# Second attention: row maxima moved by six small DMAs, products two steps at a time, three and three PSUM areas

### Which function is being tuned?

```python
b, c, n = 2, 32, 48 * 48                      # n = 2304 positions
q, k, v = conv(x, Wq, bq), conv(x, Wk, bk), conv(x, Wv, bv)   # each [b, c, n]
scores = jnp.einsum('bci,bcj->bij', q, k)
attn = jax.nn.softmax(scores, axis=-1)
out = jnp.einsum('bcj,bij->bci', v, attn)
```

### What does the change do?

The two rows of maxima are no longer made by TensorE and ScalarE: SyncE issues six DMAs for each chunk, each moving 128 numbers from a column over partitions to 128 numbers of one row. `max_parts` has one instruction fewer. `weighted_sums` is called every second step and does two steps' products. `scores` uses three PSUM areas in place of four, and the units use three in place of two (two until the projections are done). The units go one and four to a step in turn, in the order one, scores, three, scores, one. `ex` has 18 areas in place of 12 and `es` 4 in place of 2; VectorE adds exponentials only in the last chunk.

```diff
--- before.py
+++ after.py
@@ -64,16 +64,16 @@
 GROUP = 3
 STEPS = JT // GROUP
 NK = NCH * B * STEPS
-SUM_DVE = 5
-EX = 12
-O_LAG = 2
+EX = 18
+ES = 4
+O_LAG = 3
 UNITS = 15
 
 
-UNITS_AT, UNITS_AHEAD = [2, 2, 3, 3, 2, 3], 5
-PARTS_AT, ROW_AT = 4, 5
-
-COPY_AT, TOQ_AT, BACK_AT = 1, 3, 4
+UNITS_AT, UNITS_AHEAD = [1, 4, 1, 4, 1, 4], 5
+PARTS_AT = 4
+
+COPY_AT, TOQ_AT, BACK_AT = 9, 3, 4
 MAXU = [(0, 512), (512, 512), (1024, 512), (1536, 512), (2048, 256)]
 
 
@@ -200,7 +200,7 @@
         assert o <= o_u + 4 * 7 * N
         o = o_p
         ex = put("ex", [P, EX, CH], F32, o); o += 4 * EX * CH
-        es = put("es", [P, 2, CH], F32, o); o += 8 * CH
+        es = put("es", [P, ES, CH], F32, o); o += 4 * ES * CH
         fin = put("fin", [P, CH], F32, o); o += 4 * CH
         onorm = put("onorm", [P, IT, C], F32, o); o += 4 * IT * C
         res = put("res", [B * C, 2, CH], F32, o); o += 8 * CH
@@ -234,8 +234,7 @@
         rz = small[:, 100:118]
         mx = small[:, 120:150].rearrange("p (k t u) -> p k t u", k=2, t=IT)
         mrow = small[:, 152:158].rearrange("p (k t) -> p k t", k=2)
-        mhl = small[:, 160:172].rearrange("p (k t j) -> p k t j", k=2, t=IT)
-        mhr = small[:, 176:182].rearrange("p (k t) -> p k t", k=2)
+        mhl = small[:, 160:172].rearrange("p (k j t) -> p k j t", k=2, t=IT)
         rz2 = small[:, 186:189]
         bd6 = small[0:B * C, 184:185]
 
@@ -248,7 +247,7 @@
             "row_part", "row_sum",
             "tr_mm", "tr_copied", "col_part", "col_sum", "pv_mm", "pv_copied", "fin_mm", "x1_ready",
             "gn1_ready", "rstd1_ready", "g1_ready", "g1_high", "g1_low", "xbv_ready", "proj_mm", "proj_hi", "proj_rest", "proj_done",
-            "v_mm", "v_copied", "a_mm", "a_max", "m_parts", "m_mm", "m_row", "s_mm", "s_exp", "ex_sum", "ex_sum_dve", "o_mm", "o_copied",
+            "v_mm", "v_copied", "a_mm", "a_max", "m_parts", "m_row", "s_mm", "s_exp", "ex_sum", "ex_sum_dve", "o_mm", "o_copied",
             "ot_mm", "ot_norm", "o_back", "o_done", "out_done0", "out_done1", "dve", "pool"]}
 
         block = ctx.enter_context(nc.Block())
@@ -328,9 +327,22 @@
                         sp.dma_start(prob[WL:P, gi % 2, 0, 1:HS + 1], src[0:P - WL]).then_inc(S[f"halo_lo{gi % 2}"], 16)
                 if gi == 1:
                     more_match_rows(1)
+            def maxima_to_rows(n):
+
+                b, c = divmod(n, NCH)
+                sp.wait_ge(S["m_parts"], n + 1)
+                for j in range(2):
+                    for t in range(IT):
+                        sp.dma_start(qst[b][96 + j:97 + j, CH * c + P * t:CH * c + P * t + P].bitcast(F32),
+                                     mhl[:, n % 2, j, t:t + 1]).then_inc(S["m_row"], 16)
+
+            maxima_to_rows(0)
+            maxima_to_rows(1)
             for b in range(B):
                 for c in range(NCH):
                     n = NCH * b + c
+                    if n + 2 < NCH * B:
+                        maxima_to_rows(n + 2)
                     sp.wait_ge(S["o_done"], n + 1)
                     sp.dma_start(out_d[b].rearrange("c h w -> c (h w)")[:, CH * c:CH * c + CH],
                                  res[C * b:C * b + C, n % 2]).then_inc(S[f"out_done{n % 2}"], 16)
@@ -439,10 +451,10 @@
                 if sum_on_dve(step):
                     continue
                 k = GROUP * step
-                if step >= 2:
-                    pool.wait_ge(S["o_mm"], step - 1)
+                if step >= ES:
+                    pool.wait_ge(S["o_mm"], (step - ES) // 2 + 1)
                 pool.wait_ge(S["s_exp"], k + 2)
-                v = es[:, step % 2]
+                v = es[:, step % ES]
                 own(nc.gpsimd.tensor_tensor(v, ex[:, k % EX], ex[:, (k + 1) % EX], ALU.add))
                 own.wait()
                 pool.wait_ge(S["s_exp"], k + 3)
@@ -677,20 +689,12 @@
                 b, c = divmod(n, NCH)
                 t, u = divmod(i, 5)
                 k = 15 * n + i
-                if k >= 2:
-                    pe.wait_ge(S["a_max"], k - 1)
-                q0 = CH * c + P * t
-                mm(ps[:, k % 2, 0:MAXU[u][1]], qst[b][0:96, q0:q0 + P], kst[b][0:96, MAXU[u][0]:MAXU[u][0] + MAXU[u][1]],
+                if k == UNITS + UNITS_AHEAD:
+                    pe.wait_ge(S["proj_done"], 2 * NCH * B)
+                if last_unit_in_bank(k) >= 0:
+                    pe.wait_ge(S["a_max"], last_unit_in_bank(k) + 1)
+                mm(ps[:, unit_bank(k), 0:MAXU[u][1]], qst[b][0:96, CH * c + P * t:CH * c + P * t + P], kst[b][0:96, MAXU[u][0]:MAXU[u][0] + MAXU[u][1]],
                    start=True, stop=True).then_inc(S["a_mm"], 1)
-
-            def max_row(n):
-
-                pe.wait_ge(S["m_parts"], n + 1)
-                if n:
-                    pe.wait_ge(S["m_row"], n)
-                for t in range(IT):
-                    last = mm(ps[96:98, 2, P * t:P * t + P], mhl[:, n % 2, t], wt("ident"), start=True, stop=True)
-                last.then_inc(S["m_mm"], 1)
 
             def sums_to_queries(n):
 
@@ -715,55 +719,54 @@
                 b, c = divmod(n, NCH)
                 k = JT * n + j
                 if j == 0:
-                    pe.wait_ge(S["m_row"], n + 1)
+                    pe.wait_ge(S["m_row"], 32 * IT * (n + 1))
                 if k == 0:
                     pe.wait_ge(S["proj_done"], 2 * NCH * B)
-                if k >= 4:
-                    pe.wait_ge(S["s_exp"], k - 3)
-                mm(ps[:, 3 + k % 4, 0:CH], kst[b][:, P * j:P * j + P], qst[b][:, CH * c:CH * c + CH],
+                if k >= 3:
+                    pe.wait_ge(S["s_exp"], k - 2)
+                mm(ps[:, 4 + k % 3, 0:CH], kst[b][:, P * j:P * j + P], qst[b][:, CH * c:CH * c + CH],
                    start=True, stop=True).then_inc(S["s_mm"], 1)
 
             def weighted_sums(k):
 
                 n, s = divmod(k, STEPS)
-                pe.wait_ge(S["s_exp"], GROUP * (k + 1))
-                on_dve = sum(sum_on_dve(i) for i in range(k + 1))
-                if sum_on_dve(k):
+                pe.wait_ge(S["s_exp"], GROUP * (k + 2))
+                on_dve = sum(sum_on_dve(i) for i in range(k + 2))
+                if on_dve:
                     pe.wait_ge(S["ex_sum_dve"], on_dve)
-                else:
-                    pe.wait_ge(S["ex_sum"], k + 1 - on_dve)
+                pe.wait_ge(S["ex_sum"], k + 2 - on_dve)
                 if k == 0:
                     pe.wait_ge(S["v_copied"], 3)
                 if s == 0 and n:
                     pe.wait_ge(S["o_copied"], n)
-                for f in range(GROUP):
-                    mm(ps[32 * f:32 * f + 32, 7, 0:CH], vst[n // NCH][:, GROUP * s + f], ex[:, (GROUP * k + f) % EX],
-                       start=(s == 0), stop=(s == STEPS - 1))
-                mm(ps[96:128, 7, 0:CH], wt("ones")[:, 0:C], es[:, k % 2], start=(s == 0),
-                   stop=(s == STEPS - 1)).then_inc(S["o_mm"], 1)
+                for h in range(2):
+                    for f in range(GROUP):
+                        mm(ps[32 * f:32 * f + 32, 7, 0:CH], vst[n // NCH][:, GROUP * (s + h) + f],
+                           ex[:, (GROUP * (k + h) + f) % EX], start=(s + h == 0), stop=(s + h == STEPS - 1))
+                    last = mm(ps[96:128, 7, 0:CH], wt("ones")[:, 0:C], es[:, (k + h) % ES], start=(s + h == 0),
+                              stop=(s + h == STEPS - 1))
+                last.then_inc(S["o_mm"], 1)
 
             for n in range(-1, NCH * B + 1):
                 for s in range(STEPS):
                     units = [divmod(u, UNITS) for u in unit_range(n, s)]
-                    if s == ROW_AT and n + 1 < NCH * B:
-                        max_row(n + 1)
-                    if units:
-                        max_scores(*units[0])
+                    first = units[:-3] if n < 0 or len(units) > 3 else []
+                    for unit in first:
+                        max_scores(*unit)
                     if n < 0:
                         for m in second_projections(s):
                             project(m)
                     if 0 <= n < NCH * B:
                         for f in range(GROUP):
                             scores(n, GROUP * s + f)
-                    for unit in units[1:2]:
+                    for unit in units[len(first):]:
                         max_scores(*unit)
                     if n < 0:
                         for m in second_projections(s - 1) if s else []:
                             subtract_high(m)
-                    if 0 <= STEPS * n + s - O_LAG < NK:
-                        weighted_sums(STEPS * n + s - O_LAG)
-                    for unit in units[2:]:
-                        max_scores(*unit)
+                    k = STEPS * n + s - O_LAG
+                    if k % 2 and 0 < k < NK:
+                        weighted_sums(k - 1)
                     if n < 0 and s == 0:
                         values(16)
                         values(17)
@@ -790,7 +793,7 @@
 
             def sums_copy(n):
 
```

(46 more changed lines are left out.)

### What did one profiled run look like?

The page is one execution under the profiler, slowest core; times in us unless marked ns, Lnnn a source line. Parts: engine busy times, 40 slices in busy tenths (PEclk is TensorE's granted clock), DMA queues, the critical chain, the costliest instruction groups (busy, mean ns, idle before and its releaser), DMA issues.

```text
span 423.6 us, 7269 instructions
## 1 busy us (share of the span) xinstructions
PE 376.9 (89%) x2480; PEld 269.1 (64%) x2480; DVE 320.8 (76%) x581; ACT 265.1 (63%) x606; POOL 232.3 (55%) x223
## 2 busy tenths in 40 slices
PE   3799996898999998776899899999999999999995
PEld 3687985798978898753566544554554555455442
DVE  4659349988889888786766656888988888898832
ACT  2565567798977898853465835556555555655572
POOL 3162557666765556543200165686677668667851
PEclk9699999999999999999986959999999999999998
DMA  4003410551010101000000000000000000000000
GB/s 139 0 2 39 75 49 1 96 67 49 2 50 2 50 0 51 2 0 0 2 0 0 2 0 2 7 2 5 6 5 2 7 5 2 5 6 5 2 5 11
DMA packets 3444, 7.95 MB, mean 19 GB/s; under 512 B 784, under 2 KB 1424, under 8 KB 3248
## 3 DMA queue, kind: packets, MB, share of 16 engines
q1 hardware_dynamic: 3264, 7.35, 8.2%
q10 hardware_dynamic: 144, 0.14, 0.1%
HBM read 1.47 MB, written 0.59 MB: 5 GB/s over the span
## 4 chain that ended last, share of the span: by engine, by line
PE 56%; DVE 20%; ACT 8%; POOL 7%; issue 6%; DMA 1%; SPq 0%; ACTq 0%; DVEq 0%; POOLq 0%
PE ps L740 11%; PE ps L683 11%; PE ps L723 7%; PE ps L620 4%; PE ps L582 4%; POOL rsum L427 3%; PE ps L607 3%; POOL prob L402 3%; DVE es L1249 3%; ACT yt L899 3%; DVE small L1228 3%; PE ps L594 2%; DVE yb L1137 2%; DVE small L1160 2%; PE ps L710 2%
## 5 line engine op out<-in xcount | busy, mean ns | idle before, releaser
L1228 DVE TENSOR_REDUCE small<-ps 128x1 f32<-128x512 f32 (+1 forms) x180 | 109.7, 633 | 36.2 <-PE ps L683 35.7
L984 ACT ACTIVATE ex<-ps 128x384 f32<-128x384 f32 x216 | 91.4, 494 | 61.3 <-PE ps L723 61.1
L446 POOL TENSOR_TENSOR es<-ex 128x384 f32<-128x384 f32 x58 | 60.3, 1040 | 83.1 <-PE ps L742 49.1
L683 PE MATMUL ps<-kst,qst 96*128 96x512 f32 (+1 forms) x180 | 76.6, 450 | 1.6 <-DVE small L1228 1.3
L427 POOL TENSOR_TENSOR rsum<-rsum,prob 128x576 f32<-128x576 f32 x36 | 50.3, 1397 | 35.6 <-DVE rsum L1182 35.6
L740 PE MATMUL ps<-ex,vst 128*32 128x384 f32 x432 | 62.9, 512 | 7.7 <-DVE es L1249 7.4
L683 PEld LDWEIGHTS ps<-kst,qst 96*128 96x128 f32 x180 | 34.3, 201 | 44.8 <-DVE small L1228 30.4
L449 POOL TENSOR_TENSOR es<-es,ex 128x384 f32<-128x384 f32 x58 | 60.2, 1039 | 4.5
L742 PE MATMUL ps<-es,wts 128*32 128x384 f32 x144 | 61.9, 513 | 0.0
L723 PE MATMUL ps<-qst,kst 98*128 98x384 f32 x216 | 52.5, 352 | 1.8 <-ACT qst L973 1.8
L607 PE MATMUL ps<-yb,gt 120*128 120x120 f32 (+2 forms) x360 | 47.7, 279 | 1.8 <-ACT gt L833 1.4
(11 more groups left out here) (149 smaller groups left out, 593.8 us busy)
## 6 DMA issues: line engine op xcount, KB each, us to landing
prob<-prob SPq DMA_DIRECT2D x12, 252.0 KB, 2.8
mrest<-mst SPq DMA_DIRECT2D x6, 144.0 KB, 5.7
mst<-mst SPq DMA_DIRECT2D x4, 192.0 KB, 4.6
x<-in_x SPq DMA_DIRECT2D x2, 288.0 KB, 4.4
out<-res SPq DMA_DIRECT2D x12, 48.0 KB, 1.5
wts<-in_w SPq DMA_DIRECT2D x1, 512.0 KB, 5.5
wh<-wl SPq DMA_DIRECT2D x4, 108.0 KB, 3.3
wrst<-wl SPq DMA_DIRECT2D x6, 36.0 KB, 2.7
```

What stands on the lines that cost most here:

```text
L446: own(nc.gpsimd.tensor_tensor(v, ex[:, k % EX], ex[:, (k + 1) % EX], ALU.add))
L683: mm(ps[:, k % 2, 0:MAXU[u][1]], qst[b][0:96, q0:q0 + P], kst[b][0:96, MAXU[u][0]:MAXU[u][0] + MAXU[u][1]], start=True, stop=True).then_in ...
L984: A(ex[:, k % EX], ps[:, 3 + k % 4, 0:CH], ACT.Exp).then_inc(S["s_exp"], 1)
L1228: V.reduce_max(mx[:, n % 2, t, u:u + 1], ps[:, k % 2, 0:MAXU[u][1]], AX.X).then_inc(S["a_max"], 1)
```

### What were the times without the change?

| what | value |
| --- | --- |
| median of 3 runs | 424.75 us (419.8 to 425.32) |
| profiled execution, its own time | 425.41 us |
| its span in the trace | 423.6 us |
| PE busy | 376.9 us, 89% |
| VectorE (DVE) busy | 320.8 us, 76% |
| ScalarE (ACT) busy | 265.1 us, 63% |
| GpSimd (POOL) busy | 232.3 us, 55% |
| 320 to 350 us of the span: PE, DVE, ACT, POOL busy | 28.13, 25.63, 17.18, 21.21 us |
| granted TensorE clock, mean of the span | 0.959 |

### What happened to the run time?

Change in run time: +10.4%.

The changed kernel takes 467.58 us (465.67 to 467.89, four runs), the kernel before 423.71 us beside it: a ratio of 1.104, 95% interval 1.096 to 1.113. It is slower by about 44 us.

What follows compares the result with a forecast made beforehand. The prediction took the PE queue to set the pace in the second attention, a chunk taking about 14.5 us. From 424.75 us it took 11 for the lighter queue and added 16 for row waits: 430 us, range 413 to 446.

Steps and rivals of the forecast that it cites:

- the DMAs would be late: At each chunk start of the second attention: rows of maxima land after TensorE wants them, PE waiting about 1.5 us.
- the wait at 1.5 us for each chunk: PE's wait for the row DMAs at chunk starts in the second attention; over eleven chunks 16 us added.
- 4.5 us of DMAs: Six row DMAs in a row on the SP queue, per chunk: about 5 x 0.5 + 2 us.
- 3 us that TensorE still has to do: Expected time in the new order between the parts of the maxima and the next chunk's first scores: about 3 us.
- The 1.5 us for a small transfer: DMA on the SP queue: a small transfer takes 1.5 us or more from issue to landing.
- the 2 us put into the sum: Last part of the six row DMAs' time, added to five issues of 0.5 us each.
- 11 us off for the new order: PE queue of the second attention: net about 1.0 us less per chunk, over eleven chunks 11 us.
- 0.25 us three times a chunk: Added on PE: TensorE waits for exponentials, with three score areas and only three units between two batches of scores.
- 0.2 us for each of three turns: Saved on PE: three of six turns per chunk from score matmuls to products and back, 0.6 us.
- The matmuls that turned the maxima: Six matmuls per chunk taken off the PE queue in the second attention, about 0.5 us.
- The other side that the forecast named: Shorter issues or sooner parts bring rows in time at chunk starts: about 412 us; faster by over 2% had chance 0.17.

### Why was the prediction wrong?

The main cause of the measured 44 us is the path of the row maxima. Six small DMAs one behind another take 5.2 us from the maxima to the rows, TensorE needs the rows 2.4 us after the maxima, and each of eleven chunks so has an idle TensorE of 2.9 us on average, behind which the clock falls to its lower level for several us. With the same DMAs two steps earlier the kernel took 418.67 us, and with the rows made by TensorE and ScalarE again 422.8 us. With the six DMAs put into the kernel before and nothing else changed it took 453.63 us in place of 422.78, 31 us more. The wait and the clock are parts of about the same size: 16 dummy matmuls (their results are overwritten) ahead of each wait for the rows brought 467.58 down to 444.15 us (the clock, 23 us), and with the wait gone too, by the DMAs two steps earlier, the time was 418.67 us (25 us less; 29 us less from the first exponential on, as this kernel's chunks start 2 us later).

Point by point, of a forecast of 430 us with a range up to 446:

- The forecast said that the DMAs would be late and that TensorE would wait for them. That held, in the profile (31.9 us of idle time in front of the score matmuls) and in the runs.
- It put the wait at 1.5 us for each chunk, 4.5 us of DMAs against 3 us that TensorE still has to do. Both sides were off. An issue was taken as 0.51 us, from a DMA of 252 KB, and took 0.60 with 0.04 between; with 2.0 us of landing, that is 5.2 us. The 1.5 us for a small transfer was read from stores of 48 KB; the 2 us put into the sum held, so the small pieces did not land late. And the slack, TensorE's work behind the maxima, is 2.4 us: in one chunk of the trace of the changed kernel the maxima are ready at 325.35 us and TensorE's last work ends at about 327.8. Measured: 2.9 us. Over eleven chunks this term was short by (2.9 - 1.5) x 11 = 15 us.
- The sum had no term for the clock. This is the step that failed most. Behind each of the eleven waits the granted clock is 0.50 to 0.76 over the next 7 us; in the chunk whose scores start at 330.53 us, the products there take 0.86 us in place of 0.52. The run with dummy matmuls in the waits prices it at 23 us. The Trainium skill, "TensorE: Matmul & The Clock Gate", section "HAM oscillation — how this bites in real kernels", describes a matmul loop that waits for a DMA in every round, lets the clock fall each time and starts each round at half rate; this case's trace agrees, once for each chunk, though behind three of the eleven waits the first three scores still run at full rate (0.79 to 0.81 us, against 1.33 at half rate). The profile before held the warning: its granted clock is 0.58 between 240 and 255 us, behind a PE wait of 1.77 us for the first chunk's rows (the row of the wait from the timeline, then the window):

```profile
240.24 0.79 PE L723 MATMUL ps<-qst,kst 98*128 98x384 f32 x3 [1.77 <-ACT qst L973]
...
240.00:255.00 15.00, 14.66 (x56) 7.80 (x56) 8.09 (x15) 6.36 (x16) 8.97 (x10) 0.58 0.00 0
```

- The forecast also took 11 us off for the new order. What it is worth without a wait is read from the run with the DMAs two steps earlier: 13.5 us for a chunk in place of 14.7, 14 us over eleven. Of these the changed kernel gives 3 back at the start, where its first exponential comes at 243.77 us in place of 240.78. The term was right in size, and partly by luck. It charged 0.25 us three times a chunk, 8 us in all, for waits on exponentials, and took off 0.2 us for each of three turns between score and product matmuls; no row gave either figure. In the run with the DMAs two steps earlier, TensorE waits for exponentials only twice between 255 and 450 us, 0.6 us in all. What a turn costs no run shows. The matmuls that turned the maxima, put at 0.5 us a chunk, come to about 0.8 us by an estimate from two runs: 14.3 us a chunk with them and 13.5 with the DMAs two steps earlier, which moves the units as well.
- With these the sum is 430 + 15 + 23 = 468 us, measured 467.58. That it closes so well is luck as well: the terms are known to a few us. The clock is 23 us by the medians, 22 by the time from the first exponential on, and 20 by the chunks (18.1 - 16.3 us, eleven times).
- The other side that the forecast named, the rows in time and 412 us, needs the DMAs earlier. Even then the kernel took 418.67 us, as the first chunk starts 7.5 us later than before. Which of the units put ahead and the lower clock there costs how much was not tried. Part of it may be neither: the changed kernel and the one with dummy matmuls have the same work ahead of their first scores, and their first exponentials are 2.6 us apart (243.77 and 246.33 us, at granted clocks of 0.69 and 0.50 from 225 to 240 us).
- How the gain of the new order splits among the three score areas, the paired products and GpSimd's sums was not tried either. With the rows of maxima made by TensorE and ScalarE again, the new order is worth nothing in the total: 422.8 against 422.78 us, with a chunk 0.4 us shorter and a start 3.4 us later.

### What carries over to other kernels?

When a step goes from an engine to DMAs, add up issue by issue plus one landing (here five steps of up to 0.64 us on one queue, then 2.0 us from the start of the last issue: 5.2 us), and hold that against the work that the waiting engine still has between producer and consumer, counted from a timeline; then move the producer earlier rather than the consumer later. A wait of TensorE that comes back every round is to be priced twice, once as idle time and once as the matmuls behind it at half clock: here about 25 and 23 us. Whether a wait has this second price shows at once in the granted clock of the window behind it, and dummy matmuls in the wait measure it.

### What did the runs show of the hardware?

Behind a TensorE idle for 2.75 us the clock fell: granted 1.00 ahead of the wait, 0.53 in the 6.5 us behind it. With the six DMAs alone in the kernel before, it also fell behind each of eleven waits of 1.50 to 3.22 us, to 0.51 to 0.76 over 7 us. In the kernel before, where no PE wait for another engine from 290 to 380 us is over 0.8 us, it is 1.00 there.

The issue of a DMA on SyncE's queue took 0.60 us behind another issue, 0.5 KB each. The stores of 48 KB took 0.59 us right behind the six, and 0.31 us in the kernel before, where each stands alone.

A cast of 128x3 numbers on VectorE took 0.17 us for the first chunk's maxima, with GpSimd idle, and 0.93 to 1.01 us in the changed kernel from the third chunk on, ending with the GpSimd operation that was running. Timeline of the changed kernel with the rows made by TensorE and ScalarE again:

```profile
310.12 1.01 POOL L449 TENSOR_TENSOR es<-es,ex 128x384 f32<-128x384 f32 x1
310.17 0.99 DVE L1239 CAST small<-small 128x3 fp32r<-128x3 f32 x1
```

GpSimd's operation ends at 311.13, the cast at 311.16. In the kernel before this cast took 0.69 us there, as GpSimd's operation was further on when it began: VectorE pays for the rest of what GpSimd is doing, on the path from the maxima to the rows. With the DMAs two steps earlier the cast took 0.17 us and the subtraction behind it 0.91 us (0.16 elsewhere), again ending with GpSimd's operation. The Trainium skill, "SBUF — State Buffer", section "Who interferes with whom", states that a VectorE cast and a GpSimd operation can contend for a shared pair of ports, and that whichever issues first keeps the pair for its whole instruction while the other is blocked; these rows agree.
